# Left, right products and row convolution of the next group made at the end of a step, which then opens with the gates

## The edit

Of groups 1 to 3 the left and right products and their evacuations are made between the second and third down products of the step before, the row convolution after the first residual. A step of two or three stages opens with the gates, the transposes of x2 and eight convolutions. Convolutions 8 to 15 stand behind the output product, the shared expert's third chunk behind the first up products, and banks are reassigned. The search rounds of VectorE, eight for a group, are spread as 1, 2, 3 and 2 and no longer stand ahead of the recurrence. GpSimd sends the rows first, then adds the output bias, then makes the pair products 2 and 3; the pair products 0 and 1 of the next group follow its query products.

```diff
 
 def conv_bank(v, h, head):
-    if head and h >= 12:
-        return (v.tb[0], v.tb[1], v.kb[1], v.mb[0])[h - 12]
+    if head and 4 <= h < 8:
+        return (v.kb[0], v.kb[1], v.mb[0], v.mb[1])[h - 4]
     return v.mb[h % 4]
+
+
+def shared_banks(v, f, head):
+    if head:
+        return ((v.mb[2], v.mb[3]), (v.tb[0], v.tb[1]), (v.kb[0], v.kb[1]))[f]
+    return ((v.mb[0], v.mb[1]), (v.mb[2], v.mb[3]), (v.kb[0], v.kb[1]))[f]
+
+
+def votes_bank(v, head):
+    return v.mb[0] if head else v.kb[0]
 
 
...
             last.then_inc(s["kv_ready"], 1)
 
         def step(gh, gt, gs):
-            if gt is not None:
-                if gh is not None:
-                    wait(e, s["cvs"], 8 * gh + 8)
-                products(gt, 2)
-                products(gt, 3)
             if gs is not None:
                 rows_out(gs)
             if gh is not None:
                 wait(e, s["x_in"], 16 * gh + 16)
                 if gt is not None:
                     wait(e, s["x1n_s"], 4 * gh)
+                    wait(e, s["x2_s"], 4 * gh)
                 e.tensor_tensor(v.xo, v.xin, v.outb[:, None, :].to_broadcast((P, NB, D)), ALU.add)\
                     .then_inc(s["xo_s"], 1)
-                if gt is not None:
-                    wait(e, s["x2_s"], 4 * gh)
+            if gt is not None:
+                products(gt, 2)
+                products(gt, 3)
+            if gh is not None:
                 e.tensor_tensor(v.xs, v.xin, v.downb[:, None, :].to_broadcast((P, NB, D)), ALU.add)\
                     .then_inc(s["xs_s"], 1)
-                products(gh, 0)
-                products(gh, 1)
+                if gt is None:
+                    products(gh, 0)
+                    products(gh, 1)
                 wait(e, s["x1_s"], 2 * gh + 2)
                 wait(e, s["x1n_s"], 4 * gh + 4)
                 wait(e, s["xs_s"], 2 * gh + 1)
                 for f in query_products(e, v, psteps, slice(CH_DVE, CH)):
                     f()
                 psteps.end()
+                products(gh, 0)
+                products(gh, 1)
             if gs is not None:
                 store_sums(gs)
 
...
 
+            def left_right(g):
+                for c in range(C):
+                    wait(e, s["lr_done"], 4 * g + c + 1)
+                    e.activation(v.rtv[:, c, :, 3:], mb[c][:].rearrange("p (b n) -> p b n", b=NB), ACT.Identity,
+                                 bias=col(v, "right_b", c)).then_inc(s["right_s"], 1)
+                for c in range(C):
+                    wait(e, s["lr_done"], 4 * g + C + c + 1)
+                    e.activation(v.left[:, c, :], mb[C + c][:], ACT.Gelu, bias=col(v, "left_b", c)).then_inc(s["left_s"], 1)
+
             def mean_square(src, dst, name):
...
-            if head:
-                for c in range(C):
-                    wait(e, s["lr_done"], 4 * gh + c + 1)
-                    e.activation(v.rtv[:, c, :, 3:], mb[c][:].rearrange("p (b n) -> p b n", b=NB), ACT.Identity,
-                                 bias=col(v, "right_b", c)).then_inc(s["right_s"], 1)
-                for c in range(C):
-                    wait(e, s["lr_done"], 4 * gh + C + c + 1)
-                    e.activation(v.left[:, c, :], mb[C + c][:], ACT.Gelu, bias=col(v, "left_b", c)).then_inc(s["left_s"], 1)
+            if head and not tail:
+                left_right(0)
...
                         wait(e, s["x2_tr"], 2 * gt + k + 1)
                         e.activation(v.q.rearrange("p c h (i b) -> p b c (h i)", b=NB)[:, 2 * k:2 * k + 2],
                                      v.tb[k][:].rearrange("p (b c s) -> p b c s", b=2, c=C), ACT.Copy).then_inc(s["q_s"], 1)
-                for h in range(8) if head else range(8, 12):
+                for h in () if head else range(8, 12):
                     conv_out(h)
             if head:
                 for k in range(2 * C):
...
                     e.activation(v.ri[:, c, :], v.ri[:, c, :], ACT.Exp, scale=v.lru[:, 1, c:c + 1]).then_inc(s["act_a"], 1)
             if tail:
-                for h in range(8, 16) if head else range(12, 16):
+                for h in range(6) if head else range(12, 16):
                     conv_out(h)
             if head:
                 for c in range(C):
                     wait(e, s["dve_h"], HDVE * gh + 3 + 2 * c)
                     e.activation(v.th[:, c, :], v.th[:, c, :], ACT.Sqrt).then_inc(s["mult_s"], 1)
+                if tail:
+                    conv_out(6)
+                    conv_out(7)
             if not tail:
                 taps_turned(0, (kb[0], kb[1], v.tb[0], v.tb[1]))
                 taps_turned(4, mb)
             if gs is not None:
-                silu_shared(gs, 0)
-                silu_shared(gs, 1)
+                silu_shared(gs, 0, head)
+                silu_shared(gs, 1, head)
             if head:
                 e.activation(v.table[:], v.one[:], ACT.Sqrt)
                 wait(e, s["x1_s"], 2 * gh + 2)
...
                 e.activation(v.rms2, v.ss2, ACT.Sqrt, scale=1.0 / D, bias=v.eps_rms[:]).then_inc(s["rms2_s"], 1)
+                if tail:
+                    for h in range(8, 16):
+                        conv_out(h)
             if gs is not None and not head:
-                silu_shared(gs, 2)
+                silu_shared(gs, 2, head)
             if head:
                 for j in range(FJ):
                     if j == 2 and gs is not None:
-                        silu_shared(gs, 2)
+                        silu_shared(gs, 2, head)
                     wait(e, s["up_done"], 2 * FJ * gh + 2 * j + 1)
                     if j >= 2:
                         wait(e, s["h_s"], FJ * gh + j - 1)
...
                 e.activation(v.sdB, v.mv[:, 1, :, 1], ACT.Sqrt, bias=v.eps_ln[:]).then_inc(s["sdB_s"], 1)
+            if head and gh + 1 < G:
+                left_right(gh + 1)
+            if tail:
                 for k in range(2):
 
...
 
-            if head:
-                if not tail:
-                    features(0)
+            def left_right(g):
                 e.wait_ge(s["w_lr"], 16)
-                wait(e, s["xT_s"], 4 * gh + 4)
+                wait(e, s["xT_s"], 4 * g + 4)
                 for k in range(4):
                     dense(mb[k][:], v.wlr, (k + 2) % 4 * P, v.xT, "lr_done")
-            if tail:
-                e.wait_ge(s["toep_s"], HEADS // 2)
-                for h in range(4):
-                    if head:
-                        wait(e, s["right_s"] if h < 2 else s["left_s"], 2 * gh + h % 2 + 1)
-                    conv(h)
-                for h in range(4, 8):
-                    wait(e, s["conv_evac"], HEADS * gt + h - 3)
-                    conv(h)
-
+
+            def x2_transposes():
                 wait(e, s["x2_s"], 4 * gt + 4)
                 wait(e, s["x3T_s"], 2 * gt)
                 wait(e, s["logit_read"], gt)
                 for k in range(2):
                     transposes(v.x2, k, "x2_tr")
-                if head and gs is not None:
-                    wait(e, s["y_s"], 2 * gh)
-                    wait(e, s["dve_r"], RDVE * gt)
-                    votes_by_expert(gs)
-                if not head:
-                    for h in range(8, 12):
-                        wait(e, s["conv_evac"], HEADS * gt + h - 3)
-                        conv(h)
+
             if head:
                 if not tail:
+                    features(0)
+                    left_right(0)
                     keep_clock(kb[0], 3)
                 wait(e, s["cvs"], 8 * gh + 8)
                 e.wait_ge(s["w_gates"], 16)
                 for k in range(4):
-                    if tail:
-                        wait(e, s["conv_evac"], HEADS * gt + 5 + k)
-                    else:
-                        wait(e, s["right_s"] if k < 2 else s["left_s"], 2 * gh + k % 2 + 1)
+                    wait(e, s["right_s"] if k < 2 else s["left_s"], 2 * gh + k % 2 + 1)
                     dense(mb[k][:], v.wg, k * P, v.cv, "gates_done")
+            if tail:
+                e.wait_ge(s["toep_s"], HEADS // 2)
             if head and tail:
-                for h in range(8, 12):
-                    wait(e, s["gate_s"], 4 * gh + h - 7)
+                x2_transposes()
+                for h in range(4):
+                    wait(e, s["gate_s"], 4 * gh + h + 1)
                     conv(h)
                 wait(e, s["y_s"], 2 * gh)
-                wait(e, s["q_s"], 2 * gt + 2)
-                for h in range(12, 15):
+                for h in range(4, 8):
+                    wait(e, s["conv_evac"], HEADS * gt + h - 5 if h >= 6 else 0)
                     conv(h)
-                wait(e, s["conv_evac"], HEADS * gt + 9)
-                conv(15)
+            if tail and not head:
+                for h in range(4):
+                    conv(h)
+                for h in range(4, 8):
+                    wait(e, s["conv_evac"], HEADS * gt + h - 3)
+                    conv(h)
+                x2_transposes()
+                for h in range(8, 12):
```

(115 more changed lines are left out.)

## What the kernel has to compute

```python
xn = rmsnorm(x, norm1_w)
left = gelu(xn @ left_W + left_b)
cv = causal_depthwise_conv(xn @ right_W + right_b, conv_w, conv_b)   # 4 taps
r, i = sigmoid(cv @ ga_W + ga_b), sigmoid(cv @ gx_W + gx_b)
a = exp(-8 * softplus(a_param) * r)
h = scan(h[t] = a[t] * h[t-1] + sqrt(1 - a[t]**2) * i[t] * cv[t])
x1 = (left * h) @ out_W + out_b + x
x1n = rmsnorm(x1, norm2_w)
mlp = gelu(x1n @ up1_W + up1_b) * (x1n @ up2_W + up2_b) @ down_W + down_b
x2 = layernorm(x + mlp + x1)

# 16 heads of 8 channels: products of all pairs of channels of ctx, a long convolution, times x2
kv = ctx[h, i, l] * ctx[h, j, l]
y = causal_convolution(kv, ssm_kernel[h]) + kv * D[h]
x3 = layernorm(x2 + einsum('ijhl,ihl->jhl', y, x2))

# 64 experts, the best 6 of a token, at most 64 tokens for an expert, and a shared expert
scores = softmax(x3 @ gate_w.T)
moe = sum over the 6 best experts of score * (silu(x3 @ w_gate) * (x3 @ w_up)) @ w_down
out = layernorm(x3 + moe + (silu(x3 @ sh_gate.T) * (x3 @ sh_up.T)) @ sh_down.T)
```

## The kernel as it stood

| | before |
|---|---|
| median of three runs | 573.65 us (571.79 to 574.19) |
| the profiled execution | 572.9 us, span 571.1 us |
| TensorE busy | 521.8 us, 91% of the span |
| VectorE busy | 376.2 us, 66% |
| ScalarE busy | 218.8 us, 38% |
| GpSimd busy | 243.0 us, 43% |
| second step, 87.2 to 174.7 us | TensorE busy 79.75 of 87.50 us |
| fourth step, 265.6 to 355.6 us | TensorE busy 83.78 of 90.00 us |
| last step and end of the search, 355.6 to 427.0 us | TensorE busy 64.06 of 71.40 us |

### Its profile

How to read it: one execution, slowest core, us unless ns; L and a number is a source line. 1 busy time by engine, 2 the same in 40 slices (tenths; PEclk the granted TensorE clock), 3 DMA queues, 4 the chain that set the end, 5 groups by cost and what they waited for, 6 DMA issues and landing times.

```text
span 571.1 us, 6971 instructions
## 1 busy us (share of the span) xinstructions
PE 521.8 (91%) x2219; PEld 317.9 (56%) x2219; DVE 376.2 (66%) x953; ACT 218.8 (38%) x441; POOL 243.0 (43%) x281
## 2 busy tenths in 40 slices
PE   7988999988989988999997999998888999998886
PEld 3434477643377753566764458854453555554565
DVE  2563235365977776987976885799873666664197
ACT  5582124722315664234583413620302333333033
POOL 3801001867600976700694920500016577754250
PEclk9999999999999999999999999998897999999999
DMA  7901991101000201010060000799956999997897
GB/s 256 330 11 44 417 402 58 38 0 37 0 2 1 92 0 38 1 38 0 26 220 2 0 34 4 227 324 286 263 188 195 317 336 329 319 325 231 337 416 287
DMA packets 39893, 91.83 MB, mean 161 GB/s; under 512 B 4512, under 2 KB 24384, under 8 KB 39728
## 3 DMA queue, kind: packets, MB, share of 16 engines
q1 hardware_dynamic: 34864, 75.45, 39.7%
q0 software_dynamic: 4992, 15.93, 8.6%
HBM read 67.02 MB, written 24.34 MB: 160 GB/s over the span
## 4 chain that ended last, share of the span: by engine, by line
PE 66%; DVE 16%; ACT 7%; DMA 5%; issue 4%; POOL 1%; SPq 1%; DVEq 0%; POOLq 0%
PE mb L745 20%; PE mb L1022 8%; PE kb L935 7%; DMA arena<-y_dram 4%; PE kb L1042 4%; PE mb L764 3%; PE kb L894 3%; PE kb L1040 2%; PE kb L773 2%; DVE arena L1102 2%; PE mb L751 2%; PE kb L764 2%; DVE arena L1088 2%; PE mb L796 2%; PE mb L798 2%
## 5 line engine op out<-in xcount | busy, mean ns | idle before, releaser
L745 PE MATMUL mb<-arena 128*128 128x512 f32 x320 | 140.2, 594 | 7.1 <-DVE arena L1143 6.7
L430 POOL TENSOR_TENSOR arena<-arena 128x256 f32<-128x256 f32 (+7 forms) x128 | 76.0, 627 | 123.2 <-PE mb L798 123.2
L745 PEld LDWEIGHTS mb<-arena 128*128 128x128 f32 x320 | 60.1, 190 | 79.2 <-issue 70.1
L935 PE MATMUL kb<-arena 128*128 128x256 f32 x192 | 43.7, 382 | 4.9 <-DVE arena L1330 4.9
L649 ACT ACTIVATE arena<-mb,cols 128x512 f32<-128x512 f32 x24 | 16.5, 688 | 77.7 <-PE mb L745 77.7
L935 PEld LDWEIGHTS kb<-arena 128*128 128x128 f32 x192 | 35.7, 190 | 12.2 <-DVE arena L1330 7.6
L495 POOL DMA_INDIRECT y_dram<-shh,y_all x32 | 32.3, 1008 | 19.9 <-DVE shh L1477 12.2
L1022 PE MATMUL mb<-arena,x3T 128*64 128x352 f32 x224 | 39.3, 472 | 0.0
L1330 DVE SCALAR_TENSOR_TENSOR arena<-mb,cols,arena 128x512 f32<-128x512 f32 x24 | 17.9, 744 | 29.4 <-PE mb L745 29.4
L764 PE MATMUL mb<-x3T,wsh 128*128 128x512 f32 x64 | 30.3, 626 | 3.4 <-ACT arena L565 2.2
L1102 DVE TENSOR_TENSOR arena<-arena 128x704 f32<-128x704 f32 (+1 forms) x28 | 32.2, 1149 | 0.7
(11 more groups left out here) (240 smaller groups left out, 1047.9 us busy)
## 6 DMA issues: line engine op xcount, KB each, us to landing
arena<-in_w_experts_dram SPq DMA_DIRECT2D x28, 704.0 KB, 14.4
y_dram<-zeros SPq DMA_DIRECT2D x16, 768.0 KB, 11.1
arena<-y_dram SPq DMA_DIRECT2D x16, 768.0 KB, 16.8
arena<-in_w_experts_down_dram SPq DMA_DIRECT2D x56, 128.0 KB, 13.5
rows_dram<-rows POOLq DMA_DIRECT2D x4, 768.0 KB, 9.1
wextra<-in_w_experts_dram SPq DMA_DIRECT2D x4, 704.0 KB, 6.0
arena<-in_w_experts_down_dram SPq DMA_DIRECT2D x28, 96.0 KB, 14.7
arena<-in_x_dram SPq DMA_DIRECT2D x4, 512.0 KB, 3.5
```

What stands on the lines that cost most here:

```text
L430: last = e.tensor_tensor(v.kv[:, hb % 2, :, :, DOFF[d] * NB:DOFF[d] * NB + n], cx[:, :, :, 0:n], cx[:, :, :, d * NB:d * NB + n], ALU.mult)
L745: last = e.matmul(bank, w[:, c, n0:n0 + P], rhs[:, c, :], start=(c == 0), stop=(c == C - 1))
L935: last = e.matmul(kb[k][:, b * D:(b + 1) * D], v.mlp[:, j, t0:t0 + S], v.wdn[:, j, :], start=(j == 0), stop=(j == FJ - 1))
```

## A guess before measuring

TensorE was taken as nearly saturated with three groups in flight, the recurrence chain as bounding the second step. 5.4 + 6.0 - 5.5 = 5.9 us off 573.65 gave 567.7 us, range 563 to 573.

## On the chip

Run time went up by 2.4%.

The changed kernel takes 587.89 us (median of 10 runs) against 574.05 us for the kernel before on the same chips: a ratio of 1.0239, 95% interval 1.021 to 1.0268. It is slower by 2.4%, where 567.7 us were forecast.

The account below looks back on a forecast made before the run.

Parts of the forecast that it names:

- the ways to lose that it named: Last step: 5.5 us lost to the rows sent first; strongest no-gain case: top-six delays the output product, 576 us.
- half a microsecond less to lose in the last step: Last step: VectorE no longer works beside GpSimd, so the loss of about 6 us becomes 5.5 us.
- TensorE's stops of 1.10, 0.78 and 1.32 us: Before shared rows, third shared chunk and up products: 3.2 us won, 2.7 us net in each of two steps, 5.4 us.
- new waiting on evacuations: Steps with three groups in flight: about 0.5 us a step, by estimate, taken off the 3.2 us won.
- the second step gains 6.0 us: Output product 29.1 us after the opening against 35.8, 6.7 us won; convolutions behind the output give back 0.7 us.
- the last step loses 5.5 us: GpSimd sends router rows before the products for convolutions 8 to 15, delaying the query products: 5.5 us on the path.
- the top six ahead of the gate arithmetic delays the output product: On VectorE: cancels the other stops' gain, leaving the second step's gain against 8 us lost in the last, 576 us.

## Afterwards

### Why the prediction was wrong

The main cause is a collision of GpSimd with VectorE at the gates of the third and fourth step: VectorE waits there while GpSimd works, and TensorE waits for VectorE. The change lets GpSimd send the rows first. So it waits for the top six and then starts its bias and its sixteen pair products, without a gap, just as VectorE begins the gate arithmetic (284.94 and 285.67 us in the fourth step). VectorE's 128x1024 product of gate and rows then took 5.75 and 11.82 us where it takes 1.22 alone, and in the third step two 512-wide instructions took 3.80 and 3.04 us where they take 0.69. With nothing but GpSimd's pair products, and the down bias behind them, held back until the recurrence is done, 17.8 us of the changed kernel's time went away (by the traces 8.5 and 8.1 us in the two steps), the long product took 2.71 us in the fourth step, and the kernel was 0.7% faster than the one before (573.09 against 576.18 us). The forecast put this collision at nothing, and it was none of the ways to lose that it named: it counted VectorE beside GpSimd only once, as half a microsecond less to lose in the last step.

The Trainium skill's page "SBUF — State Buffer", section "Who interferes with whom", says that a VectorE instruction with two inputs in SBUF contends with a GpSimd instruction that reads SBUF and that the order of issue decides who waits. The runs agree with that: with GpSimd's output bias moved ahead of the rows, so that VectorE's long product no longer met it, the same pair products still ran beside the same arithmetic, the product took 1.35 us, and the time was 572.84 us (576.18 for the kernel before).

Point by point:

- That in the steps with three groups in flight TensorE's stops of 1.10, 0.78 and 1.32 us go, 2.7 us net a step. The stops did go; none of them is in the trace after. This is the step of the forecast that failed: it let only those stops change, allowed 0.5 us for new waiting on evacuations, and put nothing for VectorE, because it took VectorE's and GpSimd's instructions at the lengths they had before, and never laid GpSimd's new order beside VectorE's. The output product started 28.6 and 29.0 us after the opening of these steps. By the trace before, 22.2 was to be had: 29.2 in the kernel before without its left and right products (210.79 - 174.74 - 6.87 on the chain of the third step), less 5.9 for the eight convolutions that moved behind and the stop of 1.10 us. Then it ran at a granted clock of 0.61 and 0.71, a mixture of the two levels (1.2 and 2.4 GHz), after TensorE had stood still for 3.92 and 3.53 us in the third step and for 4.36 and 3.78 us in the fourth, and took 6.02 and 5.20 us instead of 3.7. That is 2.3 and 1.5 us more. Instead of 2.7 us less, the steps took 5.9 and 5.5 us more. With the pair products held back, the third step took 88.3 us against 90.9 before and the fourth 87.4 against 90.0, 2.6 us less each: the sum was right for the step without the collision.
- That the second step gains 6.0 us, since its recurrence starts earlier. It gained 3.4. Its output product came as forecast, 22.0 us after the opening. The rest was given back at the end: the stretch of the up products grew by 1.4 us (25.2 to 26.6, from the chain of waits), and the down product after it took 4.46 us instead of 2.86, at a granted clock of 0.63 instead of 1.00, after a stop of 4.19 us instead of 2.64. In the stretch of the up products VectorE's same 22 instructions were busy for 22.59 us instead of 21.04, and GpSimd for 25.00 instead of 18.61, since the pair products that the change put behind the query products began there. Four of VectorE's instructions beside them took 4.45 us instead of 3.55. So it looks like the same collision, smaller; no run was made with them moved.
- That the last step loses 5.5 us, since GpSimd's products now wait for the rows. It lost 5.8. With the rows sent after the products in the last step alone, the changed kernel's ratio to the kernel before fell from 1.0239 to 1.013, 6.3 us, and the shared rows started 14.0 us after the fourth step's end again instead of 19.8. Mechanism and size were right.
- That at worst the top six ahead of the gate arithmetic delays the output product, for 576 us. That wasn't it. VectorE's order was the same in the kernel whose pair products were held back, and its output product started 20.7 us after the opening in both steps. The output product did come late, but through VectorE's neighbour and not through VectorE's order.
- The forecast had no term for the first step. It is 1.3 us longer in the profiled execution, all of it before 26 us, and 1.1 to 2.5 us longer in those of the four variants of it that were run; the cause is open.

With both costs undone, the products held back and the last rows sent after them, the kernel took 566.56 us, 1.6% or 9.4 us less than the kernel before. So the new order of TensorE's work is worth about what was counted for it: 5.4 + 6.0 = 11.4 us, less the 2.6 us that the second step fell short, is 8.8, and in the trace of that kernel the second, third and fourth step are 3.3, 2.6 and 2.6 us shorter than before, 8.5 in sum. The two places where GpSimd starts at the wrong time cost 23.2 us by the ratios (21.2 by the spans, 586.2 and 565.0).

### What to carry to other kernels

When a change moves work on TensorE or VectorE, lay GpSimd's new timeline beside VectorE's, instruction by instruction: where GpSimd used to wait for something, a gap may have let VectorE pass, and where it now starts on VectorE's own signal the two begin together. An unbroken run of GpSimd's belongs beside work that it doesn't hold up, as in the kernel before, where the sixteen products ran beside the top six and the first search rounds in 7.39 us (6.84 undisturbed), and not beside the arithmetic that the critical path goes through. A longer busy time with the same number of instructions (VectorE 376.2 to 395.8 us here) is the first sign of it; held back, the same 953 instructions took 383.4 us.

### What the runs showed of the hardware

- One VectorE instruction was held up by a whole run of GpSimd's: it started 0.7 us after the first of eighteen and ended 1.1 us after the last, 11.82 us in all. In the third step it got through after part of the run, at 194.7, and the 512-wide instruction that came 0.8 us later was then held up for 3.80 us, until the pair products ended. The section of the Trainium skill named above says, of VectorE's two-port modes, that the engine that issues first holds the shared ports for its whole instruction; the measurement, on an instruction with two inputs, shows that the wait can span many instructions. Why VectorE passed early in one step and not in the other stays open.
- Where VectorE was not already waiting when GpSimd's run began, the two took turns: 16 products in 13.22 us instead of 6.84, while VectorE's 512-wide products took 0.83 to 1.13 us instead of 0.69. That this is the whole condition is not shown: the 512-wide instruction of the third step was issued in mid-run and was shut out all the same.
- It isn't only instructions with two tensors. The four scalings of the second norm, one tensor and a scalar each, took 3.35 us instead of 1.14 beside GpSimd's 2.34 us addition of the down bias.
- TensorE's granted clock did not follow from the length of a stop alone. With the bias ahead of the rows it stood still for 2.25 us before the output product in two steps; the product then ran at 0.68 in the one (5.41 us) and at 1.00 in the other (3.72 us).
